# Attention and FFN block, float32, one core: the first four projection chunks are interleaved with the last tiles of the FFN

**Trace summary.** The page is one execution under the profiler, slowest core; times in us unless marked ns, Lnnn a source line. Parts: engine busy times, 40 slices in busy tenths (PEclk is TensorE's granted clock), DMA queues, the critical chain, the costliest instruction groups (busy, mean ns, idle before and its releaser), DMA issues.

```text
span 1824.5 us, 29198 instructions
## 1 busy us (share of the span) xinstructions
PE 1757.4 (96%) x10596; PEld 1086.2 (60%) x10596; DVE 1414.9 (78%) x2034; ACT 1066.0 (58%) x1334; POOL 1395.6 (76%) x688
## 2 busy tenths in 40 slices
PE   6979999968999999999999999999999999999899
PEld 4758999944555555555555555555555555554499
DVE  7977888878788878878788878878887878886263
ACT  4643333315667666666667666666667666767641
POOL 3863554415898989999998999999989899999910
PEclk9999999988999999999999999999999999999899
DMA  8651221121232342233234322322332322322494
GB/s 289 243 198 49 76 107 36 47 73 47 74 96 81 96 137 85 83 91 90 80 97 125 102 86 85 91 87 87 103 119 82 106 79 86 91 77 74 163 317 145
DMA packets 164591, 195.11 MB, mean 107 GB/s; under 512 B 48352, under 2 KB 112736, under 8 KB 164192
## 3 DMA queue, kind: packets, MB, share of 16 engines
q1 hardware_dynamic: 164448, 193.25, 33.3%
HBM read 133.69 MB, written 59.51 MB: 106 GB/s over the span
## 4 chain that ended last, share of the span: by engine, by line
PE 78%; DVE 8%; issue 4%; POOL 2%; ACT 0%; DVEq 0%; POOLq 0%
PE banks L1028 19%; PE banks L1006 17%; PE banks L948 11%; PE banks L982 9%; PE banks L735 6%; PE banks L1581 5%; PE banks L754 5%; PE banks L1011 3%; DVE half_max L1072 3%; PE banks L1037 2%; POOL acc L1193 2%; DVE banks L1106 1%; DVE q_lo L1115 1%; DVE k_lo L1115 1%; PE banks L745 1%
## 5 line engine op out<-in xcount | busy, mean ns | idle before, releaser
L1193 POOL TENSOR_TENSOR acc<-acc,prob 128x1024 f32<-128x1024 f32 x384 | 918.4, 2392 | 77.0 <-ACT prob L1232 44.8
L1072 DVE TENSOR_REDUCE half_max<-banks 128x2 f32<-128x1024 f32 x512 | 627.2, 1226 | 217.7 <-PE banks L982 215.3
L1232 ACT ACTIVATE prob<-banks 128x1024 f32<-128x1024 f32 x512 | 509.8, 1023 | 397.9 <-PE banks L1011 390.5
L1028 PE MATMUL banks<-prob,v 128*64 128x512 f32 x2048 | 497.1, 606 | 0.0
L1244 ACT ACTIVATE banks<-max_all 128x1024 f32<-128x1024 f32 x256 | 263.4, 1029 | 15.3 <-DVE half_max L1072 3.4
L1028 PEld LDWEIGHTS banks<-prob,v 128*64 128x64 f32 x2048 | 124.5, 136 | 228.4 <-issue 190.1
L982 PE MATMUL banks<-k_hi,q_hi 64*128 64x512 f32 x1024 | 232.0, 450 | 17.6 <-DVE half_max L1072 16.0
L982 PEld LDWEIGHTS banks<-k_hi,q_hi 64*128 64x128 f32 x1024 | 96.5, 186 | 233.7 <-issue 125.9
L1193 POOL TENSOR_TENSOR acc<-prob,prob 128x1024 f32<-128x1024 f32 x64 | 153.7, 2402 | 91.9 <-ACT prob L1232 91.9
L948 PE MATMUL banks<-xT,wqk 128*128 128x512 f32 x768 | 217.3, 419 | 2.0 <-DVE k_lo L1115 2.0
L1006 PE MATMUL banks<-q_hi,k_hi 64*128 64x512 f32 x1024 | 204.2, 395 | 6.5 <-ACT prob L1232 6.5
(11 more groups left out here) (121 smaller groups left out, 2111.0 us busy)
## 6 DMA issues: line engine op xcount, KB each, us to landing
max_all<-max_scratch SPq DMA_DIRECT2D x64, 512.0 KB, 4.3
v_scratch<-v_out SPq DMA_DIRECT2D x32, 512.0 KB, 2.6
wqk<-wp_scratch SPq DMA_DIRECT2D x32, 512.0 KB, 3.8
v<-v_scratch SPq DMA_DIRECT2D x32, 512.0 KB, 5.9
inv_rows<-inv_scratch SPq DMA_DIRECT2D x128, 128.0 KB, 3.0
o_scratch<-o_norm SPq DMA_DIRECT2D x64, 256.0 KB, 2.2
o_in<-o_scratch SPq DMA_DIRECT2D x8, 2048.0 KB, 10.2
xn_scratch<-p_xT SPq DMA_DIRECT2D x32, 256.0 KB, 2.9
```

What stands on the lines that cost most here:

```text
L1028: ins = nc.tensor.matmul(o_ps[head * DH:(head + 1) * DH, :], v[s % 2][:, kt, at:at + DH], prob[n % SLOTS][:, head, :], start=kt == 0, stop ...
L1072: nc.vector.tensor_reduce(half_max[:, half % 2, :, t % GRP, part], guess_bank(s, i), axis=AX.X, op=ALU.max, negate=True).then_inc(half_max ...
L1193: nc.gpsimd.tensor_tensor(acc[b][:, :, :], first, prob[n % SLOTS][:, :, :], ALU.add).then_inc(added, 1)
L1232: nc.scalar.activation(prob[n % SLOTS][:, :, :], s_ps[n % 2][:, :, :], ACT.Exp).then_inc(exp_done, 1)
```

**Timings so far.**

- median of 3 runs: 1829.57 us (1826.75 to 1829.61)
- the profiled execution: time, span: 1826.29 us, 1824.5 us
- mean granted TensorE clock: 0.986
- PE busy: 1757.4 us (96%)
- DVE busy: 1414.9 us (78%)
- ACT busy: 1066.0 us (58%)
- POOL busy: 1395.6 us (76%)
- share of the chain that ended last: PE 78%, DVE 8%, issue 4%, POOL 2%

**Task.**

```python
x = L0_attn_queries
xn = _layernorm(x)
# attention: q, k, v = xn @ Wq, xn @ Wkv; q, k = rope(q), rope(k)
sim = einsum('bhid,bhjd->bhij', q, k) * SCALE
out = einsum('bhij,bhjd->bhid', softmax(sim), v)
attn = out.transpose(0, 2, 1, 3).reshape(b, n, 1024) @ Wout + bout
# FFN, xq = fp4_quant_dequant(x), in blocks of 16 along the last dimension
h = silu(fp4_linear(xn, w_gate)) * fp4_linear(xn, w_up)
ffn = fp4_linear(h, w_down)
return x + attn + ffn
```

**Change tried.** On PE, K0 is projected before the down product of tile 29 (and not after the turn of tile 30), K1 between the turn of tile 30 and the down product of tile 30, Q0 between that and the turn of tile 31, Q1 between that turn and the down product of tile 31. On ACT, the high part of K0 is copied before the copy of tile 30's result, and that of K1 after high_h of tile 31. DVE's order, the banks and what each chunk waits for (`begin`) stay.

```diff
         groups(act, group)
+        opening["scalar"](act, K0)
         copy_rest(NG - 1, GRP - 2)
         high_h(TILES - 1)
-        opening["scalar"](act)
+        opening["scalar"](act, K1)
         copy_rest(NG - 1, GRP - 1)
...
                 n = g * GRP + t
                 if t + 1 < GRP or ahead(g, 1):
                     gate_and_up(n + 1, (t + 1) % GRP)
+                if n == TILES - 1:
+                    opening["tensor"](pe, K0)
                 if ahead(g, 1):
                     turn_x(n + GRP)
...
         groups(pe, group)
-        opening["tensor"](pe)
+        opening["tensor"](pe, K1)
         down(TILES - 2)
+        opening["tensor"](pe, Q0)
         turn_h(TILES - 1)
+        opening["tensor"](pe, Q1)
         down(TILES - 1)
...
-                if r in CHUNK_ROUND and scoring(s + 2) and (s + 2, CHUNK_ROUND[r]) != (0, K0):
+                if r in CHUNK_ROUND and scoring(s + 2) and s + 2 > 0:
                     project(pe, s + 2, CHUNK_ROUND[r])
...
-        for chunk in (K1, Q0, Q1):
+        for chunk in (Q0, Q1):
             high(act, 0, chunk)
         ffn_over(act)
...
-        "scalar": lambda act: high(act, 0, K0),
-        "tensor": lambda pe: project(pe, 0, K0),
+        "scalar": lambda act, chunk: high(act, 0, chunk),
+        "tensor": lambda pe, chunk: project(pe, 0, chunk),
```

**Forecast.** The prediction took DVE to bound the kernel between the FFN and the first scores; removing its waits, 1.13 + 5.55 = 6.7 us, gave 1823 us, 6.6 less than the median before, range 1819.5 to 1827.

**After the run.** The edit hardly moved the run time (-0.4%).

| | before | after |
|---|---|---|
| median (5 runs each) | 1827.73 us (1826.75 to 1829.61) | 1820.57 us (1820.16 to 1822.14) |
| ratio of the runs | | 0.996 (95% interval 0.9949 to 0.997) |
| the profiled execution: time, span | 1826.29 us, 1824.5 us | 1822.14 us, 1820.4 us |
| mean granted TensorE clock | 0.986 | 0.987 |
| PE, DVE busy | 1757.4 us, 1414.9 us | 1756.9 us, 1417.8 us |

The change made the kernel 7.2 us faster (0.4%). Busy times are as before within 3 us; what went is waiting.

A forecast was written before the change was run, and what follows sets the result against it.

The forecast's parts named there:

- What DVE does or waits for ahead of the maxima is paid in full: Between FFN and first scores: DVE's waits before its first maximum at 391.09 us count fully in the kernel's time.
- Bound by DVE: Between FFN and first scores: DVE turns four chunks, takes 16 maxima; PE goes on only after the last, at 426.46 us.
- The size, 1.13 + 5.55 = 6.7 us: At the FFN's end: DVE's waits for K0 and K1 vanish, so the maxima start 6.7 us earlier, near 384.4.
- Each chunk comes in time, Q0 with some 0.6 us to spare: K0, K1, Q0, Q1 ready near 368, 372.5, 376.5, 378.5 us; DVE wants them at 371.1, 373.9, 377.1, 380.3.
- The down product of tile 31 ends later, and that is off the path: On PE at the FFN's end: it ends about 2 us later, near 381; Q0's high part still comes before 383.1.
- The loads behind the FFN's end: Behind the FFN: these loads start 2 us later and are off the path.
- ACT's order: ACT's in-order waits could hold down products and loads longer than DVE gains: a few us, about 1832; chance of slower 0.03.
- The whole remainder shifts: After the first scores PE sets the pace, and everything behind moves earlier with the maxima, by 6.7 us.

**Why the prediction was right.**

The main cause of the 7.2 us: between the FFN and the first attention scores the time depends on when VectorE (DVE) has turned four chunks (K0, K1, Q0, Q1). Before the change it waited 1.13 us for K0 and 5.55 us for K1, which TensorE (PE) projected late; with the new order it waits for neither. From DVE's last addition of the FFN to the end of the 16 maxima that the first scores need, it took 57.5 us before and 50.5 after.

The forecast was 1823 us, from 1819.5 to 1827, and the changed kernel took 1820.57. It was reckoned from a median of 1829.57 us in three runs of the kernel before; five runs gave 1827.73. So the gain, forecast as 6.6 us and measured as 7.2, is the closer test of the reasoning than the time itself, which came out 2.4 us under the forecast.

**What DVE does or waits for ahead of the maxima is paid in full.** Predicted, and confirmed: with five added reductions on DVE (11.0 us) ahead of the maxima, the changed kernel's 1820.57 us became 1831.31, 10.7 more. The kernel before took 1827.73. "Bound by DVE" was too simple for the maxima themselves, though. PE and DVE take turns there: of the 36.6 us from the first maximum to the end of the last, the chain of waits before the change has 14.7 us on PE (four projections of 2.87 us, each behind two matmuls of 0.8), and DVE waits for these projections 1.48, 0.68, 0.88 and 0.68 us. The forecast did not need more than that this whole stretch starts earlier, and it did.

**The size, 1.13 + 5.55 = 6.7 us.** Predicted as DVE's waits for K0 and K1; measured 7.0 in the trace and 7.2 between the medians (interval of the ratio 0.9949 to 0.997, or 5.5 to 9.3 us). The 0.3 us beyond the sum are small: an instruction on DVE that does not wait starts up to 0.1 us before the one ahead of it ends (372.05 against 371.24 + 0.89), twice, and one later wait, for a projection between the maxima, went from 1.48 to 1.37 us.

**Each chunk comes in time, Q0 with some 0.6 us to spare.** Predicted from the old rows and met: Q0's projection ends at 375.56 + 1.74 = 377.30 and DVE takes it at 377.95; Q1's ends at 379.75 and is taken at 381.18. That all four must come early, and not just the one with the long wait before it, three runs show. With K0 alone moved nothing was gained (1827.09 us beside 1827.98): DVE's wait only moved on to K1 and grew to 6.75 us. With K0 and K1 moved the gain was 3.8 us, and DVE waited 3.70 for Q0. With K1, Q0 and Q1 moved and K0 in its old place it was 6.1 us, and DVE waited 1.14 for K0.

**The down product of tile 31 ends later, and that is off the path.** Predicted near 381 on the old time line. It ends at 379.58 + 2.75 = 382.33, which is 381.3 with the execution's late start of 1.02 taken off, 2.2 us later than before (379.11), and no wait of DVE's appears from it. The loads behind the FFN's end, which had been forecast 2 us later and off the path, were issued from 384.63 us and not 381.40, 2.2 us later with the same 1.02 taken off, and no DMA stands in the chain of waits from 360 us to the first scores.

**ACT's order.** It was taken as the strongest way to a slower kernel, since ScalarE (ACT) copies K0's high part (DVE then subtracts it to get the low part) ahead of a result copy that the last down product needs. It held nothing up: that result copy started as soon as PE had the result, 0.52 us after ACT had become free. It turned out the other way round: with that copy back behind tile 31's transposed h, the kernel took 1823.72 us, 3 us of the gain were lost, and DVE waited 1.85 us for K0's high part and 0.97 for Q0's (the latter behind two products on PE that ran 1.7 us longer in all, at a granted clock of 0.50), while in the changed kernel it waits for neither. The Trainium skill ("TensorE: Matmul & The Clock Gate", section "Architectural detail: the array is 16× 32×32, not 1× 128×128") says that the queues of ACT and DVE are strictly first in, first out; the trace of this kernel agrees, since DVE stood idle for those 1.85 us before K0's low part although Q0's projection, next in its order, had been ready from 374.62 + 1.74 = 376.36 us.

**"The whole remainder shifts" behind the first scores.** This is the step that held least well. In the profiled execution 1.3 us of the 7.0 came back right behind the maxima (5.6 us instead of 4.3 up to the next turn), as the first scores ran at a granted clock of 0.50 where they had 1.00 before. The forecast had no term for the clock. Whether the change causes it is open. Each kernel was profiled once. Of the seven, three took 4.3 us there and four 5.6; all four had K0 in its new place, and so had one of the three. But with K0 alone moved the kernel was no slower than before (1827.09 us beside 1827.98), where a constant 1.3 us would put it at the edge of what its runs allow (up to 1.0007 of before). With K0 put back and the other three moved, the stretch up to the maxima was 1.4 us longer than with all four moved and the first scores 1.3 us shorter; the medians (1821.9 and 1820.57) differ by 1.3, where the two would nearly cancel if the scores always went that way. And 27 runs of the kernel before, unchanged, spread from 1826.44 to 1829.3 us, 13 of them up to 1827.52 and 13 from 1828.2 on, so steps of this size come without any edit. The long rest behind kept its length, 1392.4 to 1393.3 us in all seven.

**What to carry to other kernels.**

At a seam between two stages, look for the engine that will set the pace of the next stage, and put what it waits for first into the idle gaps and in between the last work of the stage that ends, even if that work's own end moves back (here 2.2 us, with no wait from it). A wait before one item of a series is the lateness of the whole series: move all its items, and the copies on other engines that belong to them, or the wait only moves to the next one. Such a gain can be summed from the rows beforehand: write down when the engine would want each item if it never waited, and beside it when the new order delivers that item. If all come in time, the gain is the sum of the old waits.

**What the runs showed of the hardware.**

In the stretch of the maxima PE was busy for two thirds of the time, with gaps, and the granted clock changed between its two levels, 0.50 and 1.00. On average it was 0.60 from 391 to 427 us before (PE busy 23.8 of 36 us), 0.64 from 388 to 421 after (21.9 of 33). A projection of six matmuls that takes 1.4 us in the FFN takes 2.87 there, four times on the path, in both kernels. The chain of waits of before, then of after:

```profile
379.11 1.40 PE banks L948 x6
...
394.20 2.87 PE banks L948 x6
```

```profile
388.27 2.87 PE banks L953 x6
391.14 0.02 issue
391.16 0.69 DVE crossed L1100
```

The first scores began at either level. The first six of their matmuls (second row) in the chain of waits, with the full change and then with K0 put back:

```profile
421.80 0.76 PE banks L987 x2
422.56 1.28 PE banks L1011 x6
```

```profile
423.11 0.50 PE banks L986 x2
423.61 0.69 PE banks L1010 x6
```

The Trainium skill ("TensorE: Matmul & The Clock Gate", Part 1) states two levels, 1.2 and 2.4 GHz, of which the lower is the default that activity lifts, and that the point of the rise differs from run to run. The windows agree with the levels (0.50 and 1.00), and the 4.3 and 5.6 us fit a rise at varying points. With the full change the last projection between the maxima ended at 416.75 us, the clock (in windows of 1 us) rose near 418.5, fell near 421.9, just as the first scores began, and rose again near 425.3. Before the change that projection ended at 422.69, the clock rose near 423.5 and stayed up through the scores, which began at 427.7. So the rise stood 1.7 us behind the projection in the one and 0.8 us in the other.

A maximum over 1024 columns in PSUM took DVE 1.23 us, and one over 2048 columns in SBUF 2.2 us (11.05 / 5).
